# All steps of five engine queues placed anew in a fused scan and feed-forward kernel, and two products moved from GpSimd to VectorE

## What was changed

Nearly every slot number in the table differs. Scans and decays stay on their grid, the choice of the products with C that POOL makes is the same and only their places differ, and in the last pass POOL makes no product with up (before: the last two of four groups). The core of the diff, with the first line or lines of the long entries:

```diff
-                  (0, 0, 1, 1))
+                  (0, 0, 0, 0))
...
-    "make_a": (-134,),
-    "constants": (-49,),
-    "conv": (-135, -120, -114, -110, -69, -2, 32, 48, 59, 67),
-    "conv_silu": (-137, -125, -65, -46, -22, -13, 39, 50, 54, 62),
-    "conv_u": (-22, 9, 45, 52, 64, 68),
-    "project_x": (-116, -29, 68, 184, 288),
-    "keep_x": (-116, -7, 63, 185, 308),
-    "project_dt": (-115, 20, 68, 210, 297),
...
-    "dt_ln": (-111, 30, 92, 216, 335),
-    "lost": (-108, -49, 88, 206, 327),
-    "log": (-96, -22, 90, 212, 338),
-    "delta": (-89, -16, 91, 222, 352),
-    "delta_u": (-88, -14, 91, 224, 357),
-    "times_b": (-87, -79, -74, -64, -62, -54, -52, -11, -7, 4, 34, 74, 74, 84, 88, 92, 124, 128, 131, 139, 150, 151,
...
-    "c_pool": (-53, -43, -43, -43, -43, -8, -8, 25, 25, 25, 25, 25, 25, 25, 117, 117, 144, 144, 155, 155, 155, 168,
...
+    "make_a": (-80,),
+    "constants": (-100,),
+    "conv": (-86, -85, -40, -27, -25, 10, 11, 21, 41, 54),
+    "conv_silu": (-122, -122, -87, -56, -26, 20, 31, 39, 55, 67),
+    "conv_u": (-9, 20, 42, 45, 61, 67),
+    "project_x": (-55, -18, 17, 179, 291),
+    "keep_x": (-101, -17, 31, 180, 299),
+    "project_dt": (-50, -12, 54, 196, 295),
...
+    "dt_ln": (-99, 21, 94, 216, 335),
+    "lost": (-86, -55, 60, 203, 318),
+    "log": (-82, -36, 64, 215, 343),
+    "delta": (-76, -24, 71, 219, 364),
+    "delta_u": (-46, -5, 71, 221, 368),
+    "times_b": (-103, -100, -93, -87, -62, -53, -49, 2, 30, 44, 44, 44, 46, 50, 60, 90, 111, 137, 138, 142, 150, 161,
...
+    "c_pool": (-29, -2, -2, -2, -2, 23, 23, 36, 36, 36, 36, 36, 36, 36, 104, 104, 172, 172, 172, 172, 172, 180, 180,
...
```

More of the change, by code:

```diff
@@ L135 @@
 SLOT = {
-    "make_a": (-134,),
-    "constants": (-49,),
-    "conv": (-135, -120, -114, -110, -69, -2, 32, 48, 59, 67),
-    "conv_silu": (-137, -125, -65, -46, -22, -13, 39, 50, 54, 62),
-    "conv_u": (-22, 9, 45, 52, 64, 68),
-    "project_x": (-116, -29, 68, 184, 288),
-    "keep_x": (-116, -7, 63, 185, 308),
-    "project_dt": (-115, 20, 68, 210, 297),
-    "dt_abs": (-116, -4, 69, 188, 313),
-    "dt_exp": (-116, 8, 73, 193, 313),
-    "dt_more": (19, 19, 77, 204, 314),
-    "dt_ln": (-111, 30, 92, 216, 335),
@@ L148 @@
-    "lost": (-108, -49, 88, 206, 327),
-    "log": (-96, -22, 90, 212, 338),
-    "delta": (-89, -16, 91, 222, 352),
-    "delta_u": (-88, -14, 91, 224, 357),
-    "times_b": (-87, -79, -74, -64, -62, -54, -52, -11, -7, 4, 34, 74, 74, 84, 88, 92, 124, 128, 131, 139, 150, 151,
[3 rows of a table removed]
-    "c_pool": (-53, -43, -43, -43, -43, -8, -8, 25, 25, 25, 25, 25, 25, 25, 117, 117, 144, 144, 155, 155, 155, 168,
[3 rows of a table removed]
-    "seed_y": (-59, 102, 154, 222, 278, 342, 420, 459, 551),
-    "sum_half": (51, 72, 86, 129, 174, 210, 235, 266, 281, 306, 337, 380, 412, 435, 487, 504, 592, 638),
@@ L162 @@
[L162 to L200, removed]
@@ L201 @@
-    "down": (133, 134, 212, 212, 274, 297, 326, 385, 385, 404, 471, 472, 574, 577, 672, 773),
-    "add_down": (145, 215, 285, 317, 354, 403, 416, 476, 559, 660, 766, 814),
+    "make_a": (-80,),
[6 more added lines that the diff above has]
+    "project_dt": (-50, -12, 54, 196, 295),
@@ new lines @@
+    "dt_abs": (-101, -3, 68, 200, 316),
+    "dt_exp": (-101, 0, 68, 202, 319),
+    "dt_more": (15, 15, 71, 205, 320),
+    "dt_ln": (-99, 21, 94, 216, 335),
[4 more added lines that the diff above has]
+    "times_b": (-103, -100, -93, -87, -62, -53, -49, 2, 30, 44, 44, 44, 46, 50, 60, 90, 111, 137, 138, 142, 150, 161,
[3 rows of a table added]
+    "c_pool": (-29, -2, -2, -2, -2, 23, 23, 36, 36, 36, 36, 36, 36, 36, 104, 104, 172, 172, 172, 172, 172, 180, 180,
[3 rows of a table added]
@@ new lines @@
+    "seed_y": (-69, 80, 132, 200, 277, 342, 391, 466, 534),
+    "sum_half": (53, 59, 102, 128, 186, 194, 236, 254, 283, 298, 331, 367, 416, 452, 502, 529, 586, 683),
+    "gate_y": (61, 71, 118, 132, 184, 196, 241, 261, 300, 327, 355, 391, 447, 448, 510, 519, 641, 706),
+    "gate_stats": (-93, -13, 158, 222, 423, 482),
+    "gate_aggr": (-90, -12, 162, 223, 423, 482),
+    "gate_power": (-127, -120, 179, 218, 435, 481),
+    "gate_silu": (-76, -29, 185, 230, 444, 486),
+    "turn_y": (69, 145, 202, 259, 307, 381, 456, 567, 708),
@@ new lines @@
+    "add_y": (72, 138, 196, 266, 330, 391, 464, 559, 707),
+    "ffn_stats": (73, 141, 198, 268, 341, 393, 468, 559, 723),
+    "ffn_aggr": (78, 143, 199, 270, 342, 395, 469, 561, 725),
+    "ffn_power": (48, 146, 195, 262, 343, 416, 472, 708, 795),
+    "ffn_norm": (85, 150, 207, 279, 348, 405, 476, 580, 739),
+    "turn_x": (80, 154, 216, 279, 324, 397, 462, 585, 720),
+    "keep_xt": (92, 152, 212, 284, 348, 411, 480, 597, 743),
+    "route": (220, 282, 463, 616, 764),
+    "top2": (219, 289, 483, 586, 742),
@@ new lines @@
+    "route_exp": (216, 289, 481, 643, 770),
+    "route_w": (222, 291, 491, 621, 743),
+    "gate": (82, 97, 107, 125, 156, 161, 184, 188, 225, 225, 225, 239, 247, 247, 252, 263, 279, 279, 289, 292, 298,
+             298, 307, 318, 340, 348, 356, 366, 403, 417, 427, 449, 464, 467, 477, 504, 509, 513, 517, 550, 606, 628,
+             633, 677, 725, 742, 764, 780),
+    "tanh": (99, 102, 109, 127, 160, 164, 181, 186, 223, 227, 232, 241, 247, 250, 254, 269, 288, 291, 295, 303, 323,
+             323, 334, 341, 359, 374, 381, 385, 420, 438, 439, 454, 480, 485, 491, 492, 496, 511, 519, 527, 608, 646,
+             648, 715, 745, 771, 771, 780),
@@ new lines @@
+    "silu": (97, 112, 115, 132, 164, 173, 182, 191, 223, 228, 235, 243, 244, 255, 256, 271, 289, 293, 297, 300, 324,
+             327, 330, 346, 361, 375, 383, 384, 424, 435, 439, 452, 485, 486, 493, 494, 494, 511, 523, 527, 585, 646,
+             648, 696, 696, 696, 696, 696),
+    "up": (94, 111, 117, 133, 162, 168, 189, 192, 220, 229, 235, 244, 245, 250, 253, 258, 283, 284, 293, 293, 298,
+           307, 315, 323, 344, 361, 361, 380, 406, 436, 443, 454, 480, 486, 502, 509, 519, 533, 558, 559, 626, 636,
+           647, 664, 753, 764, 765, 781),
@@ new lines @@
+    "keep_up": (125, 125, 125, 132, 132, 169, 189, 189, 228, 236, 237, 240, 246, 246, 246, 262, 293, 293, 305, 305,
+                305, 305, 305, 358, 371, 371, 381, 386, 386, 386, 453, 459, 487, 490, 490, 490, 490, 490, 490, 550,
+                550, 550, 658, 721, 721, 721, 721, 721),
+    "hidden": (102, 122, 130, 140, 174, 185, 192, 194, 220, 221, 227, 240, 250, 256, 256, 283, 288, 295, 297, 307,
+               327, 331, 332, 366, 371, 376, 405, 417, 428, 447, 459, 467, 490, 492, 493, 501, 514, 520, 529, 590,
+               642, 667, 722, 740, 747, 747, 753, 762),
@@ L203 @@
+    "turn_h": (249, 252, 259, 264, 269, 288, 304, 309, 319, 343, 344, 385, 512, 516, 525, 554, 565, 565, 648, 704,
+               709, 781, 781, 795),
+    "keep_h": (251, 252, 268, 278, 288, 294, 328, 335, 340, 360, 373, 395, 498, 507, 515, 551, 552, 553, 672, 721,
+               736, 795, 798, 798),
+    "down": (145, 151, 209, 211, 264, 296, 321, 387, 387, 399, 457, 459, 561, 572, 719, 799),
+    "add_down": (153, 215, 283, 316, 348, 403, 421, 481, 552, 563, 725, 795),
 }
```

## What the kernel has to compute

```python
def scan_layer(ctx, z):                     # ctx (4, 256, 128), z = layernorm(x)
    u = silu(causal_conv4(ctx @ in_proj.T) + conv_b)            # 256 channels
    dt_low, Bm, Cm = split(x_proj @ u, [8, 24])                 # 16 states each
    delta = softplus(dt_proj @ dt_low + dt_proj_b)
    for t in range(256):                    # state: 256 channels x 16
        state = state * exp(delta[t] * A) + (delta[t] * u[t]) * Bm[t]
        y[t] = sum(state * Cm[t], over states)
    return (y + D * u) * silu(z)

x = x + scan_layer(ctx, layernorm(x))                           # layer 0
n = layernorm(x);  x = x + (silu(n @ wg.T) * (n @ wu.T)) @ wd.T # 1024 hidden
x = x + scan_layer(ctx, layernorm(x))                           # layer 1
w = softmax of the top 2 of (x @ gate_w), zero for the other six
x = x + sum_e w[e] * ((silu(x @ w1[e]) * (x @ w3[e])) @ w2[e])  # 176 hidden each
```

## The kernel as it stood

| | |
|---|---|
| time, median of 3 runs | 366.78 us (366.72 to 367.2) |
| the profiled execution's own time | 371.45 us |
| its span | 368.6 us |
| mean granted clock of PE | 0.949 |
| PE busy | 322.0 us (87%), 1700 matmuls |
| DVE busy | 287.1 us (78%) |
| ACT busy | 262.2 us (71%) |
| POOL busy | 273.8 us (74%) |

### Its profile

The page is one execution under the profiler, slowest core; times in us unless marked ns, Lnnn a source line. Parts: engine busy times, 40 slices in busy tenths (PEclk is TensorE's granted clock), DMA queues, the critical chain, the costliest instruction groups (busy, mean ns, idle before and its releaser), DMA issues.

```text
span 368.6 us, 5571 instructions
## 1 busy us (share of the span) xinstructions
PE 322.0 (87%) x1700; PEld 217.1 (59%) x1700; DVE 287.1 (78%) x402; ACT 262.2 (71%) x561; POOL 273.8 (74%) x212
## 2 busy tenths in 40 slices
PE   3877498649988989599889999999999999999996
PEld 2642143237666647345664667778877756776765
DVE  1170998899989979869998789989999779966130
ACT  2499998877756989868765889854687786743271
POOL 0117999999999999789974999999999467331211
PEclk9989599858999999889989999999999999999999
DMA  7369756963874530018332530078230114000000
GB/s 227 115 159 227 307 110 152 318 259 98 193 145 108 121 106 17 1 33 196 87 86 57 122 102 15 2 167 153 54 76 11 29 30 115 2 15 17 0 14 14
DMA packets 33437, 37.42 MB, mean 102 GB/s; under 512 B 3288, under 2 KB 31896, under 8 KB 32640
## 3 DMA queue, kind: packets, MB, share of 16 engines
q1 hardware_dynamic: 33120, 36.81, 38.7%
q10 hardware_dynamic: 288, 0.26, 0.3%
HBM read 18.97 MB, written 1.31 MB: 55 GB/s over the span
## 4 chain that ended last, share of the span: by engine, by line
PE 23%; POOL 19%; issue 8%; DVE 4%; ACT 4%; POOLq 0%; ACTq 0%; DVEq 0%
POOL ring L1184 9%; PE gen L696 8%; PE gen L727 4%; POOL ring L1197 4%; PE hp L696 3%; POOL hid L1204 3%; PE yps L645 2%; PE gen L716 2%; DVE ring L993 1%; ACT upc L921 1%; ACT hp L847 1%; POOL rstd L1213 1%; POOL val L508 1%; POOL val L503 1%; POOL val L518 1%
## 5 line engine op out<-in xcount | busy, mean ns | idle before, releaser
L1184 POOL TENSOR_TENSOR ring<-spread,bcrep 128x1024 f32<-128x1024 f32 (+2 forms) x72 | 151.4, 2118 | 4.5 <-DMA spread<-val 3.7
L847 ACT ACTIVATE hp<-spread,par 128x256 f32<-128x256 f32 (+2 forms) x288 | 115.5, 443 | 25.0 <-DVE ring L1000 16.3
L993 DVE TENSOR_TENSOR_SCAN hp<-hp,ring 128x1024 f32<-128x1024 f32 (+2 forms) x53 | 104.3, 1968 | 3.5 <-POOL ring L1184 2.0
L696 PE MATMUL gen<-w,xnt 128*128 128x352 f32 x216 | 74.1, 484 | 6.5 <-ACT upc L921 4.1
L1204 POOL TENSOR_TENSOR hid<-th,upc 128x352 f32<-128x352 f32 (+1 forms) x25 | 26.2, 1052 | 47.5 <-ACT upc L921 27.8
L696 PEld LDWEIGHTS gen<-w,xnt 128*128 128x128 f32 x216 | 39.7, 195 | 32.1 <-ACT upc L921 6.2
L1000 DVE TENSOR_TENSOR ring<-hp,bcrep 128x1024 f32<-128x1024 f32 (+1 forms) x53 | 56.0, 1057 | 0.8
L993 DVE TENSOR_TENSOR_SCAN ring<-hp,ring 128x1024 f32<-128x1024 f32 x19 | 43.3, 2282 | 3.9 <-ACT hp L847 3.9
L1197 POOL TENSOR_TENSOR ring<-ring,bcrep 128x1024 f32<-128x1024 f32 x19 | 44.7, 2356 | 0.0
L613 PE MATMUL gen<-ctxt,hid 128*128 128x512 f32 (+1 forms) x64 | 31.7, 658 | 12.9 <-DVE hid L1123 7.7
L727 PE MATMUL gen<-w,hid 128*128 128x256 f32 x176 | 39.9, 381 | 0.1
(11 more groups left out here) (118 smaller groups left out, 399.3 us busy)
## 6 DMA issues: line engine op xcount, KB each, us to landing
spread<-val SPq DMA_DIRECT2D x112, 128.0 KB, 2.3
bcrep<-bc_rows SPq DMA_DIRECT2D x32, 256.0 KB, 6.5
w<-w_t SPq DMA_DIRECT2D x3, 1408.0 KB, 8.7
spread<-val SPq DMA_DIRECT2D x32, 64.0 KB, 2.0
xs<-x SPq DMA_DIRECT2D x2, 512.0 KB, 7.5
wg<-w_gate_t SPq DMA_DIRECT2D x1, 1024.0 KB, 5.1
wu<-w_up_t SPq DMA_DIRECT2D x1, 1024.0 KB, 6.9
wd<-w_down_t SPq DMA_DIRECT2D x1, 1024.0 KB, 9.0
```

The costliest lines, as they stand in the source:

```text
L696: last = nc.tensor.matmul(ps[:, 0:EC], tokens(p)[:, k, i * P:(i + 1) * P], w[:, k, EC * c:EC * (c + 1)], start=(k == 0), stop=(k == KX - 1))
L847: ins = nc.scalar.activation(states(hp[k % 2][:], p, n)[:, m, :], spread[:, g, 0, h, 0:n], ACT.Exp, scale=aneg[:, a:a + 1])
L993: nc.vector.tensor_tensor_scan(by_b if c_on_pool(k) else tile, tile, by_b, 0.0, ALU.mult, ALU.add)\
L1184: ins = nc.gpsimd.tensor_tensor(to, spread[:, g, 1, h, 0:n].unsqueeze(1).to_broadcast([P, NM, n]), rows_bc(p, 0), ALU.mult)
```

## Timing with the edit

The edit cost 1.9% of the run time.

The changed kernel takes 375.02 us (median of six runs, 373.64 to 377.24). The kernel before takes 367.98 us (six runs, 366.72 to 370.1). The ratio is 1.0186, with a 95% interval of 1.0146 to 1.0227: some 7 us slower. The profiled execution spans 373.2 us, where the one before spanned 368.6.

The account below looks back on a forecast made before the run. The prediction took PE to set the pace from 200 us on, with gains only earlier and at the end: 366.8 - 1 - 1 - 0.7, or about 364.1 us. It predicted 364 us, range 356.5 to 370.5 us.

Parts of the forecast that it names:

- the head gains about 1 us: Head of the kernel: taps scaled earlier and unit 1's logarithm moved ahead on POOL were expected to save 1 us or so.
- its queue is only permuted: Head, POOL's queue: POOL stays full and does the same products with B and C, only in another order.
- the third unit's convolution can start sooner: Head: second layer's taps are scaled before the first unit's logarithm chain, while VectorE waits, allowing this; part of 1 us.
- POOL full at the head: 60 to 80 us: POOL is busy for 19.73 of 20 us with products feeding the scans, and stays full after the change.
- The rival named: Head: new POOL and VectorE order leaves PE waiting some 4 us more in 40 to 200 us; chance of slower 0.30.
- 1 us from PE's waits in 140 to 200 us: Middle of the kernel: fewer and shorter PE waits were expected to save another 1 us, an estimate.
- 0.7 us at the end: After the last matmul: two products with up leave POOL, gaining up to 1.1 us; later router weights take part back.
- PE sets the pace from 200 us on: From 200 us: PE is busy for 29.44 of 30 us in 260 to 290 us, so no order can win there.

## Afterwards

### Why the prediction was wrong

**The main cause.** The change moved slots, and from the slots a table also picks the PSUM bank, the buffer that a matmul writes, of every PE step. At the head it put five steps in a row on one bank and a sixth behind a bank that ACT frees late; PE's queue then held up ACT's, DVE's and through them POOL's. With three steps of the head put on other banks, by one number that moves no instruction, the changed kernel took 368.45 us beside 369.2 us for the kernel before: ratio 0.9974 (0.9946 to 1.0002), where the change had 1.0186. In the two profiles the end comes 6.2 us earlier (spans 367.0 and 373.2 us). The reverse holds too: with four steps put on one bank and all queues as before, the kernel before took 379.15 us beside 368.92 us.

| start of, us | before | changed | changed, banks put right |
|---|---|---|---|
| scan 0 | 37.12 | 39.79 | 35.02 |
| scan 3 | 45.99 | 54.22 | 44.88 |
| scan 8 (pass 1) | 63.27 | 72.08 | 62.74 |
| scan 24 (pass 3) | 132.12 | 138.69 | 130.14 |
| last addition | 365.88 | 370.46 | 364.32 |

Against the kernel with the banks put right the changed one is 9.3 us late at scan 8 and 6.1 at the end. The 3.2 us between were given back on the way: 0.8 us by scan 24, 1.1 us by scan 27, and 1.3 us around 290 us, where PE of the kernel with the banks put right ran at a granted clock of 0.50 (1.2 GHz) from 290 to 293 us after 1.85 us of work in 286 to 289 us, and PE of the changed kernel at 1.00 (2.4 GHz) at the same place, 7.5 us later. What took the first 1.9 us was not traced.

**The step that failed: the head gains about 1 us, as "its queue is only permuted" and "the third unit's convolution can start sooner".** The convolution started at 28.54 instead of 24.13 us, and scan 8 was 8.8 us late where a gain was counted on. The taps were indeed scaled early, and the wait for them (2.62 us before) was gone, but the convolution stood behind the read of another one's bank. With the banks put right it still started only at about 25.3 us, behind unit 1's; the 0.5 us that the head then gains at scan 8 came by another way, which was not traced. The prediction followed the order of queues and the data, and took the buffers for unchanged. That ACT's `u` or `pos` releases a convolution that reads neither is the sign of it in the trace. The Trainium skill says under "Perfetto Trace Analysis", section "Matmuls", that independent matmul groups should rotate through different PSUM banks so that the reading of one overlaps the matmuls of the next. This trace agrees: with five uses in a row on one bank scan 0 came at 39.79 us, with three steps moved to other banks at 35.02.

**POOL full at the head: true before, not after.** Its busy time in 40 to 60 us fell from 19.78 to 11.30 us; with the banks put right it is 19.86. A share near 100% did not show that it would stay the limit.

**The rival named, early scans held behind the logarithm chain by the new order of POOL's and DVE's queues, about 370 us: the effect was seen, its cause was another.** Scan 3 was held in DVE's queue, by 8.2 us, but behind a convolution that waited for a bank. With POOL's order at the head put back alone the kernel still took 374.92 us, and with the queues kept and the banks put right the delay was gone. The range, which ended at 370.5 us, was too low since no rival had a wait of this size.

**1 us from PE's waits in 140 to 200 us, and 0.7 us at the end: in the profiles both have the right sign once the banks are put right, and both are smaller.** Of the 60 us from 140 to 200 PE is then busy for 54.0, in the kernel before for 51.6, so it idled less there. But from scan 8 to the addition of pass 8's y the kernel with the banks put right needs 278.77 us and the kernel before 279.35, so 0.6 us came from the whole middle. From that addition to the last one it needs 22.81 us instead of 23.26: 0.45 us, and the change as made also 22.81. The 2.3 us between the last matmul of gate and up and the transposes shrank to none, but eight transposes that ran inside them before now follow that matmul, and the router stands among the gate and up matmuls; what the router alone took back was not measured. Together with 0.5 us at the head that is 1.6 us in the profiles, where 2.7 us were forecast. In the timed runs it is about 1 us, and the interval of the ratio, 0.9946 to 1.0002, does not exclude none. The profiled execution of the kernel before spans 368.6 us, more than each one timed beside the experiments (364.9 to 367.9 us), so how the 1.6 us divide is uncertain.

**PE sets the pace from 200 us on: its share held, the claim is not shown.** In 260 to 290 us PE is busy for 29.28 of 30 us, 29.44 before. But POOL is busy for 29.77 us there, and the chain of waits of the changed kernel's profile runs in this stretch through POOL's products with B (L1184) and C (L1197) and not through PE:

```profile
by line: POOL ring L1184 49.0%; issue 20.4%; POOL ring L1197 17.1%; POOL hid L1204 8.8%; POOL rstd L1213 4.7%; POOL nmean L1215 1.1%; POOL shift L1218 0.9%; POOL ve L1210 0.5%; POOLq L1181 0.5%; POOLq L413 0.1%; POOLq L1209 0.1%
```

No run isolates the order of that stretch, so whether one could win there stays open.

### What to carry to other kernels

When a change moves steps, ask what else is computed from their places: buffers, banks and semaphore counts may be picked from the same table. When a matmul is released by an engine whose result it does not read, look for a shared bank, and undo the assignment alone before the order. Follow every later use of a buffer that you swap: twice here the wait only moved on, and no time was won (382.19 and 377.45 us, where the change as made took 375.02).

### What was not expected of the hardware

PE's next work after waits was slower, at the lower clock. Eight 128x512 matmuls of the convolution took 5.37 us in the changed kernel (at 28.54 us): the granted clock there was 0.50 (1.2 GHz) from 30 to 33 us, after PE had worked for only 3.4 of the 8.5 us before. In the kernel before with the shared bank they took 5.78 us (at 30.82 us), at 0.50 until 35 us, after a wait of 7.80 us, 3.75 us of work and another wait. The same eight took 3.70 us in the kernel before at 30.17 us, at 1.00 (2.4 GHz), right behind 6 us of other matmuls. So these waits cost more than their own length.
